# Attention scores from float32 operands in four row groups instead of stacked bfloat16 parts

### What is the reference?

```python
q = (hidden @ Wq) * f ** (-0.5)     # 16 heads, f = 16
k, v = hidden @ Wk, hidden @ Wv
A = einsum('bhcf,bhsf->bhcs', qi, ki) ** 2 * mask
o = (phi_q @ S + A @ v) / (phi_q @ z + A.sum(-1) + EPS)
S, z = S + phi_k^T v, z + phi_k.sum
...
return o @ Wo
# after it: D = euclidean(small, large); R = dtw(D); backtrack; add
# after it: gelu(h @ W1 + b) @ W2 + b
```

### What was edited?

Queries and keys stay float32 in SBUF, in the row order of the projection: 32 rows hold two neighbouring heads. ScalarE writes the queries twice, with a per-row factor of 0.25 or 0 by head parity, so that a product over 32 rows with unmasked keys yields one head. A step's scores are four such products, in the four row groups of the array, each into its own PSUM bank. Gone are the three VectorE operations per projection tile, the stores of parts and the loads of stacks, and the constants for them; the zeros that fill the distance buffer in DRAM move to another tile, the rings for features and keys grow from 2 to 4, that of squared scores from 5 to 6. The scores of both head pairs are one unit of the plan now, and the start of the plan is reordered. VectorE gets three small operations at the start for the parity factors, GpSimd 10 more selections for the constants.

```diff
-RINGS = 3
 GM = NG // 2
-PARTS = 3
-Q_PART = [0, 0, 0, 1, 1, 2]
-K_PART = [0, 1, 2, 0, 1, 0]
-STACK = len(Q_PART) * HD
+PHI_RING, K_RING = 4, 4
...
-A_PAIRS = 5
+A_PAIRS = 6
...
-    plan = n0[:4] + n1[:2] + n0[4:] + t + [("coef", 0), ("coef", 1)] + q[:2] + [("bits",)] + v[:1] + [("coef", 2)] + wexp[:2] + q[2:3] + wexp[2:] + q[3:]
-    plan += n1[2:] + v[1:] + [("idle", 2)] + both(0)
-    start = ktok(0, 0) + phi(0, 0)
+    plan = n0[:4] + n1[:2] + n0[4:] + t + [("coef", 0), ("coef", 1)] + q[:2] + v[:1] + [("scores", 0, 0), ("bits",), ("coef", 2)] + wexp[:2] + q[2:] + v[1:] + n1[2:]
+    start = chain(0)[:1] + wexp[2:3] + ktok(0, 0)[:1] + chain(0)[1:2] + wexp[3:] + ktok(0, 0)[1:] + phi(0, 0)
...
-            return 4.4 * widths[u[2]] / HALF
+            return 9.4 * widths[u[2]] / HALF
...
-        QP = view(2 * 2 * PARTS * HALF // 2, BF16).rearrange("p (m s c t) -> p m s c t", m=2, s=2, c=PARTS)
         SNT = view(KD * HALF).rearrange("p (k t) -> p k t", k=KD)
+        ZERO = SNT.rearrange("p k t -> p (k t)")[:, 0:FILL]
...
-        QST = view(RINGS * GH * HALF // 2, BF16).rearrange("p (u j t) -> p u j t", u=RINGS, j=GH)
-        KST = view(RINGS * GH * HALF // 2, BF16).rearrange("p (u j t) -> p u j t", u=RINGS, j=GH)
+        QM = view(2 * NG * HALF).rearrange("p (u g t) -> p u g t", u=2, g=NG)
+        KF = view(2 * GM * HALF).rearrange("p (u m t) -> p u m t", u=2, m=GM)
...
-            def part_out(b, i):
-
-                h, m, s = i // 4, i // 2 % 2, 1 - i % 2
-                sp.wait_ge(s_split, b * 8 + i + 1)
-                dst = qk_dram[b, s].rearrange("c (m p) t -> m p c t", m=2)[m]
-                sp.dma_start(dst[:, :, h * HALF:(h + 1) * HALF], QP[:, m, s]).then_inc(s_parts_out[m][s], 16)
-
-            def stack_in(r):
-
-                b, h, g = r // NO, r // NG % 2, r % NG
-                for s in range(2):
-                    sp.wait_ge(s_parts_out[g // GM][s], 16 * (2 * b + h + 1))
-                if r >= RINGS:
-                    sp.wait_ge(s_qk, 2 * round_done(r - RINGS))
-                for slot in range(len(Q_PART)):
-                    rows = slice(slot, STACK, len(Q_PART))
-                    for i, (dst, part) in enumerate(((QST, Q_PART), (KST, K_PART))):
-                        src = qk_dram[b, i, part[slot]].rearrange("(g j d) t -> g d j t", g=NG, j=GH)[g]
-                        sp.dma_start(dst[rows, r % RINGS], src[:, :, h * HALF:(h + 1) * HALF]).then_inc(s_stack[r % RINGS], 16)
...
+            rows = PICKS.rearrange("p (d i) -> p d i", i=HD)
+            for d_step in (0, 1):
+                for h in range(-d_step, 8):
+                    pick(pool.affine_select(out=rows, in_=rows, compare_op=ALU.not_equal, fill=1.0, base=-HD * h,
+                                            pattern=[[-d_step, MAIN // HD], [-1, HD]], channel_multiplier=1))
+            rows = PICKX.rearrange("p (j f) -> p j f", j=GH)
+            for c in range(4):
+                pick(pool.affine_select(out=rows, in_=rows, compare_op=ALU.not_equal, fill=1.0, base=-EXTRA * c,
+                                        pattern=[[-32, GH], [-1, EXTRA]], channel_multiplier=1))
...
-                if unit == 0:
-                    pool.wait_ge(s_zero, 16)
-                if unit >= 2:
-                    old_b, old_c, old_g = phis[unit - 2]
+                if unit >= PHI_RING:
...
-                    if b or h:
-                        act.wait_ge(s_parts_out[m][s], 16 * (2 * b + h))
                     act.wait_ge(s_ready, ready(*u))
-                    if s == 1 and h == 0:
-                        nc.scalar.activation(KF[:, m], psW[:, bank(*u)], ACT.Copy)
-                    nc.scalar.activation(QP[:, m, s, 0], psW[:, bank(*u)], ACT.Copy, scale=0.25 if s == 0 else 1.0).then_inc(s_part1, 1)
+                    if b:
+                        act.wait_ge(s_qk, 2 * half_done(b - 1, h))
+                    if s == 1:
+                        nc.scalar.activation(KF[:, slot(b, h), m], psW[:, bank(*u)], ACT.Copy).then_inc(s_free[bank(*u)], 1)
+                    else:
+                        act.wait_ge(s_parity, 1)
+                        nc.scalar.activation(QM[:, slot(b, h), GM * m], psW[:, bank(*u)], ACT.Copy, scale=PARITY[:, 0:1])
+                        nc.scalar.activation(QM[:, slot(b, h), GM * m + 1], psW[:, bank(*u)], ACT.Copy, scale=PARITY[:, 1:2]).then_inc(s_free[bank(*u)], 1)
                 elif kind == "scores":
-                    _, b, n, a = u
+                    _, b, n = u
                     N, G = widths[n], b * NS + n
-                    act.wait_ge(s_qk, 2 * G + a + 1)
-                    if 2 * G + a >= A_PAIRS:
-                        act.wait_ge(s_av, (2 * G + a - A_PAIRS) // 2 + 1)
-                    nc.scalar.activation(A[:, (2 * G + a) % A_PAIRS, :, 0:N], psS[:, a, :, 0:N], ACT.Square).then_inc(s_sq, 1)
+                    for a in range(2):
+                        act.wait_ge(s_qk, 2 * G + a + 1)
+                        if 2 * G + a >= A_PAIRS:
+                            act.wait_ge(s_av, (2 * G + a - A_PAIRS) // 2 + 1)
+                        nc.scalar.activation(A[:, (2 * G + a) % A_PAIRS, :, 0:N], psS[:, a, :, 0:N], ACT.Square).then_inc(s_sq, 1)
...
+            for e in range(GM):
+                vec(nc.vector.tensor_reduce(PARITY[:, e:e + 1], IDENT.rearrange("p (j e d) -> p e j d", j=GH, e=GM)[:, e], axis=AX.XY, op=ALU.add))
+            settled()
+            nc.vector.tensor_scalar(PARITY, PARITY, 0.25, None, ALU.mult).then_inc(s_parity, 1)
...
-                elif kind == "qk":
-                    _, b, i = u
-                    h, m, s = i // 4, i // 2 % 2, 1 - i % 2
-                    if b or h:
-                        dve.wait_ge(s_parts_out[m][s], 16 * (2 * b + h))
-                    part = [QP[:, m, s, c] for c in range(PARTS)]
-                    dve.wait_ge(s_part1, b * 8 + i + 1)
-                    if b or i:
-                        dve.wait_ge(s_split, b * 8 + i)
-                    nc.vector.scalar_tensor_tensor(out=R1, in0=psW[:, bank(*u)], scalar=0.25 if s == 0 else 1.0,
-                                                   in1=part[0], op0=ALU.mult, op1=ALU.subtract).then_inc(s_free[bank(*u)], 1)
-                    dve.wait_ge(s_free[bank(*u)], made(*u))
-                    vec(nc.vector.tensor_copy(part[1], R1))
-                    settled()
-                    nc.vector.tensor_tensor(out=part[2], in0=R1, in1=part[1], op=ALU.subtract).then_inc(s_split, 1)
...
-            def scores(b, n, a):
-
-                what = steps[n][2]
-                G, r = b * NS + n, ring(b, n)
-                if n in first_of and a == 0:
-
-                    pe.wait_ge(s_stack[r % RINGS], 16 * 2 * len(Q_PART) * (r // RINGS + 1))
-                if what == "past" and b == 0 and a == 0:
+            def scores(b, n):
+
+                g, qc, what, _ = steps[n]
+                G, m = b * NS + n, g // GM
+                if n in first_of and g % GM == 0:
+
+                    for i in (4 * qc + 2 * m, 4 * qc + 2 * m + 1):
+                        pe.wait_ge(s_free[bank("qk", b, i)], made("qk", b, i))
+                if what == "past" and b == 0:
                     pe.wait_ge(s_pick, N_PICK)
-                if G:
-                    pe.wait_ge(s_sq, 2 * G + a - 1)
-                queries, keys, h0 = QST[0:STACK, r % RINGS], KST[0:STACK, r % RINGS], steps[n][1] * HALF
-                for j in range(2):
-                    blocks = blocks_of(steps[n])
-                    if what == "own":
-                        for kt, col, q0, N in blocks:
-                            ins = nc.tensor.matmul(psS[:, a, j, col:col + N], keys[:, 2 * a + j, kt * P - h0:(kt + 1) * P - h0],
-                                                   queries[:, 2 * a + j, q0 - h0:q0 - h0 + N], start=True, stop=True)
-                    else:
-                        q0, N = blocks[0][2], widths[n]
-                        ins = nc.tensor.matmul(psS[:, a, j, 0:N], PICKS[0:STACK], queries[:, 2 * a + j, q0 - h0:q0 - h0 + N], start=True, stop=True)
-                ins.then_inc(s_qk, 1)
+                blocks = blocks_of(steps[n])
+                for block in blocks:
+                    kt, col, q0, N = block
+                    for a in range(2):
+                        if G and block == blocks[0]:
+                            pe.wait_ge(s_sq, 2 * G + a - 1)
+                        for j in (2 * a, 2 * a + 1):
+                            rows, queries = slice(32 * j, 32 * j + 32), QM[:, slot(b, qc), g, q0 - qc * HALF:q0 - qc * HALF + N]
+                            keys = PICKS if what == "past" else KF[:, slot(b, qc), m, kt * P - qc * HALF:(kt + 1) * P - qc * HALF]
+                            ins = nc.tensor.matmul(psS[:, a, j % 2, col:col + N], keys[rows], queries[rows], start=True, stop=True)
+                        if block == blocks[-1]:
+                            ins.then_inc(s_qk, 1)
...
-                    pe.wait_ge(s_split, b * 8 + 8)
```

(101 more changed lines are left out.)

6 lines of the change are left out of this document (1 added, 5 removed).

### What did one profiled run look like?

The page is one execution under the profiler, slowest core; times in us unless marked ns, Lnnn a source line. Parts: engine busy times, 40 slices in busy tenths (PEclk is TensorE's granted clock), DMA queues, the critical chain, the costliest instruction groups (busy, mean ns, idle before and its releaser), DMA issues.

```text
span 874.5 us, 12945 instructions
## 1 busy us (share of the span) xinstructions
PE 723.2 (83%) x4211; PEld 401.6 (46%) x4211; DVE 520.5 (60%) x1990; ACT 344.0 (39%) x519; POOL 264.0 (30%) x486
## 2 busy tenths in 40 slices
PE   8635788999879899948868773688999996999998
PEld 6412344345334344423324331335467485558567
DVE  4513358745576854379999997654789886240000
ACT  2312445574445565635553451452521400340220
POOL 7008263236572155732152570121011010200200
PEclk8867899999988899969988985798999998999999
DMA  7451213323323222322222311304244033100001
GB/s 227 130 193 45 79 49 106 112 83 101 100 71 110 85 65 91 114 68 87 91 77 63 113 45 53 82 8 97 78 75 61 15 48 64 13 1 25 24 13 36
DMA packets 78894, 65.53 MB, mean 75 GB/s; under 512 B 24607, under 2 KB 76499, under 8 KB 78827
## 3 DMA queue, kind: packets, MB, share of 16 engines
q1 hardware_dynamic: 71403, 54.22, 21.3%
q0 software_dynamic: 5344, 8.39, 5.3%
q10 hardware_dynamic: 2080, 2.10, 0.7%
HBM read 37.17 MB, written 27.50 MB: 74 GB/s over the span
## 4 chain that ended last, share of the span: by engine, by line
DVE 33%; PE 29%; issue 4%; DMA 3%; SPq 2%; ACT 1%; POOL 1%; DVEq 0%; ACTq 0%; POOLq 0%
PE psW L1737 7%; PE psS L1727 6%; DVE FOLD L1243 5%; DVE FOLD L1185 4%; PE psS L1492 3%; PE psO L1515 3%; DVE FOLD L1241 2%; DVE FOLD L1240 2%; DVE FOLD L1183 2%; SPq L701 2%; PE psW L1636 2%; DVE FOLD L1182 2%; DMA MORE<-dist 1%; DMA dist<-ARENA 1%; DVE STATS L1304 1%
## 5 line engine op out<-in xcount | busy, mean ns | idle before, releaser
L1019 ACT ACTIVATE ARENA<-psS 128x768 f32<-128x768 f32 (+1 forms) x224 | 198.1, 903 | 133.6 <-PE psS L1492 123.7
L896 POOL TENSOR_SCALAR_AFFINE_SELECT ARENA<-ARENA 128x256 f32<-128x256 f32 (+1 forms) x192 | 100.2, 526 | 311.1 <-ACT ARENA L1019 308.2
L1492 PE MATMUL psS<-ARENA 96*128 96x128 bf16 (+3 forms) x512 | 109.2, 322 | 16.7 <-ACT ARENA L1019 16.5
L1737 PE MATMUL psW<-W2E,ARENA 128*128 128x256 f32 x512 | 111.7, 379 | 1.8 <-DVE X L1358 1.4
L1737 PEld LDWEIGHTS psW<-W2E,ARENA 128*128 128x128 f32 x512 | 96.7, 189 | 17.5 <-DVE X L1358 1.8
L1515 PE MATMUL psO<-ARENA 128*17 128x512 f32 (+3 forms) x1024 | 96.0, 473 | 0.0
L1492 PEld LDWEIGHTS psS<-ARENA 96*128 96x128 bf16 x512 | 41.1, 103 | 109.3 <-issue 57.5
L1579 PE MATMUL psW<-XX,ARENA 128*128 128x512 f32 x128 | 71.7, 678 | 14.8 <-DVE ARENA L1341 6.8
L1112 ACT ACTIVATE ARENA<-psS,BEFF 128x512 f32<-128x512 f32 x64 | 43.7, 687 | 89.7 <-PE psS L1727 89.7
L921 POOL TENSOR_TENSOR ARENA<-ARENA 128x448 f32<-128x448 f32 x64 | 64.5, 1028 | 0.0
L1727 PE MATMUL psS<-XX,MIXA 128*128 128x512 f32 x128 | 56.2, 593 | 0.7 <-ACT XX L1071 0.7
(11 more groups left out here) (191 smaller groups left out, 1083.8 us busy)
## 6 DMA issues: line engine op xcount, KB each, us to landing
ARENA<-qk_parts SPq DMA_DIRECT2D x384, 64.0 KB, 2.2
qk_parts<-ARENA SPq DMA_DIRECT2D x32, 384.0 KB, 2.7
X<-in_x POOLq DMA_DIRECT2D x3, 1024.0 KB, 6.0
dist<-ARENA SPq DMA_DIRECT2D x1, 2560.0 KB, 8.3
MORE<-dist SPq DMA_DIRECT2D x16, 160.0 KB, 2.4
out<-X ACTq DMA_DIRECT2D x2, 1024.0 KB, 4.6
out<-BIAS POOLq DMA_DIRECT2D x2, 1024.0 KB, 10.6
out<-ARENA POOLq DMA_DIRECT2D x8, 256.0 KB, 4.5
```

Of the source, the lines that this page charges most:

```text
L896: pool.affine_select(out=blk, in_=blk, compare_op=ALU.is_ge, fill=0.0, base=0, pattern=lanes + [[1, P]], channel_multiplier=-1).then_inc(s ...
L1019: nc.scalar.activation(A[:, (2 * G + a) % A_PAIRS, :, 0:N], psS[:, a, :, 0:N], ACT.Square).then_inc(s_sq, 1)
L1492: ins = nc.tensor.matmul(psS[:, a, j, col:col + N], keys[:, 2 * a + j, kt * P - h0:(kt + 1) * P - h0], queries[:, 2 * a + j, q0 - h0:q0 - ...
L1737: ins = nc.tensor.matmul(sums, HGE[:, h, m, c:c + P], W2E[:, m, 0:D], start=m == 0, stop=m == HT - 1)
```

### What were the times without the change?

| what | us |
|---|---|
| median of three runs (lowest, highest) | 875.65 (871.27, 877.23) |
| the profiled execution's own time | 876.23 |
| its span in the trace | 874.5 |
| TensorE busy / weight loads / VectorE / ScalarE / GpSimd | 723.2 / 401.6 / 520.5 / 344.0 / 264.0 |
| 51 to 72 us: TensorE / VectorE busy | 0.04 / 1.81 |
| 100 to 345 us: TensorE / VectorE busy | 216.97 / 151.03 |
| 345 to 373 us: TensorE / VectorE busy | 25.78 / 11.94 |
| 373 to 545 us: TensorE / VectorE busy | 118.41 / 153.84 |
| 700 to 875 us: TensorE / VectorE busy | 159.77 / 54.55 |

### Faster or slower?

The kernel now needs 4.9% less time.

The changed kernel took 831.97 us (median of four; 829.56 to 832.25), the kernel before 873.97 us beside it. The ratio is 0.9512, 95% interval 0.947 to 0.9553. The profiled execution's span is 830.4 us.

The account below looks back on a forecast made before the run. TensorE was taken as the limit up to about 373 us and after 545 us, VectorE in between. Gains of 20 + 6 + 9 + 14 + 6 = 55 us off 875.65 gave 820 us, range 793 to 848 us.

Parts of the forecast that it names:

- The hole: TensorE's 21.1 us idle up to 72.1 us, waiting through GpSimd for dist's zero fill queued behind stack loads: about 20 us gained.
- The early start: Start of the kernel: the first scores need no round trip and can start some 8 us sooner, minus 6 us.
- The wait at the start of the warp: VectorE's 17.0 us wait for the distances, whose store is issued only after stack loads: minus 9 us.
- VectorE's splits: In the VectorE-bound stretch between about 373 and 545 us, the splits are 15.1 us of work: minus 14 us.
- The scores on TensorE: Scores cost the same if row groups overlap; weight loads plus 8 us, vanished waits about 14 back: net minus 6 us.
- The strongest rival: Row groups do not overlap, 4.2 instead of 1.04 us per 512 columns: near 1050 us; slower by over 1%: 0.04.

### Why was the prediction right, and where its sum was wrong?

The forecast was 820 us with a range of 793 to 848 us; 832 us were measured, a ratio of 0.951 to the kernel before. The time fell inside the range, but by luck: two large errors of the sum nearly cancelled, some 24 us too little for the work that left VectorE and some 26 us too much for the scores on TensorE.

**Main cause of the outcome.** The largest part of the gain is the work that left VectorE: the three operations by which it split each projection tile of queries or keys into bfloat16 parts, 32 tiles in all. The second is one transfer's place in a queue, and the new score products took part of both back. Issuing the load of Wo and the fill of the distance buffer ahead of the first stores and loads of these parts in SyncE's order, with no other change, brought the kernel before from 876.7 to 854.6 us. Leaving out the splits as well (the scores then come from the first bfloat16 parts alone and lose their lower bits) brought it to 816.8 us. The float32 scheme did not add to that: the changed kernel took 832.0 us, and 837.4 us with the start of its plan in the old order. So 22 us came from the queue, 38 us from VectorE, 3 to 5 us from the start of the plan, and about 20 us were given back.

**The hole: right.** The prediction took 20 us for the stretch up to 72 us in which TensorE and GpSimd waited for the fill behind 36 stack loads. Measured alone it was 22 us, and it was not filled by another wait.

**The early start: right in size, wrong in its reason.** The prediction took 6 us because the first scores need no round trip of their operands through DRAM. They do come 17 us earlier, but with the old order of the plan they came at 35.8 us against 38.6 us before; the order of the plan brings the rest, and 3 to 5 us of the time.

**The wait at the start of the warp: wrong.** The prediction took 9 us, since the store of the distances came right behind stack loads in SyncE's queue. VectorE waited 17.0 us before and 16.0 us after. The distances themselves were ready only at 364.8 and 365.4 us, and their two stores were issued at 367.1 and 367.6 us, 2.4 us later at most: a transfer that comes behind others in a queue is not thereby late because of them. The time of the last operation that makes its data should have been read.

**VectorE's splits: right in one stretch, priced at nothing outside it.** The prediction counted only the eight projection tiles inside the stretch from 373 to 545 us, where VectorE is busy nearly throughout: 15.1 us of work and 14 us of time. It gave the other 24 tiles nothing but a part of some vanished waits. Left out in the kernel before, the splits gave 38 us; put back into the changed kernel, they cost 30 us. The term of 14 us itself came true: with the fill issued first in both kernels, the one without splits was 24 us ahead at the start of this stretch and 39 us at its end. The failed step is the zero for the rest, those 24 us. About 14 us of them fall in sequence 1, which took 131.8 us with the splits and 117.9 us without. There VectorE was busy for 62% of the time and TensorE for 88%. In a fixed plan an engine that is idle for a third of a stretch can still come late at each place where another waits for it. TensorE's idle time fell by 6.6 us there; one wait of 3.0 us for VectorE is gone, and one of 2.5 us for a square of ScalarE, which itself had stood behind a wait of 3.55 us for VectorE; in both cases VectorE had just worked on a split. The rest is busy time: the same instructions took 7.3 us less at a granted clock of 0.94 instead of 0.90. Why the clock was higher was not tested.

That VectorE held the projection's bank is not the reason: with the bank released by ScalarE and the three operations beside it, the kernel took 870.1 us, not less than the 862.0 us with the bank held.

**The scores on TensorE: mechanism right, size wrong.** The strongest rival, row groups that run one after another, would have given 1050 us. They overlap: four float32 products over 512 columns in four row groups took 1.07 us, while one such product over 128 rows takes two records of 0.43 us in the feed-forward part, 0.86 us (8.58 us from the start of 20 records to the next start). The rival's price was too high as well: it took 4.2 us for four products one after another, where four times 0.86 us are 3.4 us. The Trainium skill, "TensorE: Matmul & The Clock Gate", section "Measured speedup vs the span model", gives a measured speedup of 3.07 for four row tiles with 512 columns. This trace comes near it with 4 times 0.86 over 1.07, that is 3.2, if a product over 128 rows is taken as the base; none over 32 rows ran alone. The timeline of the changed kernel shows the 20 records:

```profile
717.53 8.75 PE L1680 MATMUL psS<-XX,MIXA 128*128 128x512 f32 x20
726.11 1.89 PE L1656 MATMUL psW<-CTX,ARENA 103*128 103x256 f32 x8
```

But the prediction set "the same cost" against 1.04 us for the bfloat16 scores of a step over 512 columns, added 8 us for weight loads, and with 14 us of vanished waits forecast a net gain of 6 us. Such a step before took 0.97 us, and all scores held TensorE for 121.9 us after, against 110.9 us before and 108.6 us in the kernel before without splits. That this is time on the path is shown by reading only the upper 16 bits of each word in the same row groups: the scores shrank from 121.9 to 46.9 us and the kernel from 832.0 to 797.6 us. At that rate, half of what TensorE saves, the 13 us more would be worth some 7 us of the 20 us given back; this is an estimate, as the rate was measured over a saving of 75 us. The remaining 13 us are not settled. ScalarE's second write of the queries, the two head pairs in one unit of the plan, and the wait of TensorE for both of them were not tried one by one.

**The granted clock.** With the scores in float32, the last sequence with attention gained nothing over the one before: squares were 44.2 us ahead at its start and 43.1 us at its end. VectorE's rows of the warp were up to 55 us ahead in between and fell back. These windows are that sequence in the kernel before, in the changed one, and in the kernel before with the fill first and without splits:

```profile
454.40:607.00 152.60, 109.78 (x780) 52.73 (x773) 112.25 (x435) 64.88 (x92) 49.27 (x86) 0.83 0.28 67
```

```profile
410.20:564.00 153.80, 121.83 (x922) 56.55 (x915) 105.92 (x420) 65.07 (x94) 48.38 (x86) 0.81 0.16 31
```

```profile
403.80:549.40 145.60, 108.61 (x781) 52.28 (x774) 104.91 (x424) 64.63 (x93) 48.36 (x86) 0.83 0.29 70
```

So 8 of the 15 us between the last two kernels arise here. The mean granted clocks of 0.83, 0.81 and 0.83 lie between its two levels of 1.2 and 2.4 GHz. At the lower one a burst of four float32 products over 384 columns took 1.59 us instead of 0.86 us; how much of the 8 us is the clock was not tested.

### What carries over to other kernels?

Don't price the work of an engine at zero because another is busier in that stretch: in a plan of fixed order, some 60 us of VectorE work that the prediction priced at 14 us gave 38 us when it was left out, and only such a run shows it. Before a new data path is built to get rid of a wait, try what the wait needs alone: moving one fill, with the load ahead of it, to the front of the queue gave half of what the whole change gave. And when a change bundles several removals with a new scheme, measure the removals without the scheme, even where results then lose precision: here the scheme that makes it right to drop the splits cost about 20 us itself, and the width of its operands was worth 34 us.

### What did the runs show of the hardware?

Products in row groups of 32 rows overlap, for float32 as for bfloat16: at the full clock four products over 512 columns took 1.07 us and 0.33 us, while one float32 product over 128 rows took 0.86 us and one bfloat16 product over 96 rows 0.24 us.

VectorE's split operations were stretched only while GpSimd worked beside them. In the two runs with the splits put back into the changed kernel, a cast from SBUF to SBUF took 426 to 428 ns when it ran alone and up to 1111 ns beside GpSimd. The first operation of a split took at most 693 ns while one of its two operands came from PSUM, though GpSimd was busy beside 13 of the 32; with both operands in SBUF 6 of 32 took longer, up to 1004 ns, each beside GpSimd.
